# Transposing DMAs issued from ScalarE's queue instead of SyncE's, and VectorE's load wait placed behind the odd band

## What was changed

The turns leave SyncE's program. ScalarE issues the turn of group g+1 in its step g, directly behind the rounding of the odd band, and waits for that group's split of f there; the first turn is issued before the loop. SyncE keeps the loads and the stores. VectorE's wait for a load moves from ahead of the odd band's rest to behind it.

```diff
--- before.py
+++ after.py
@@ -218,6 +218,8 @@
         t_done = sem("t_done")
         windows_read = sem("windows_read")
         sp_paced = sem("sp_paced")
+        act_paced = sem("act_paced")
+        dve_paced = sem("dve_paced")
         odd_done = sem("odd_done")
         even_done = sem("even_done")
         oh_ready = sem("oh_ready")
@@ -285,17 +287,6 @@
             START = 16 * (AHEAD - GROUPS)
             sp.sem_inc(y_stored, START)
 
-            def transpose(g, j, first=False):
-
-                sl = small_slot(j)
-                sp.wait_ge(fl_ready, g + 1)
-                sp.sem_inc(sp_paced, 1)
-                if not first:
-                    sp.wait_ge(windows_read, g - 1)
-                    sp.sem_inc(sp_paced, 1)
-                sp.dma_start_transpose(ft[:, sl, :, :].rearrange("p a (q c) -> p (a q) c", c=CM),
-                                       fp[:, :, :].rearrange("p a m -> p (a m)")).then_inc(t_done, 16)
-
             def store(k, loads=True, earlier=True):
 
                 sp.wait_ge(y_added, Y_START + y_no(k + 1, 1))
@@ -317,8 +308,6 @@
 
             def step(n, j, plain):
                 g = group_no(n, j)
-                if plain or g + CONV_LEAD < CHUNKS:
-                    transpose(g + CONV_LEAD, j + CONV_LEAD)
                 if plain or g > 0:
                     loads = plain or g - 1 < CHUNKS - AHEAD
                     store(g - 1, loads, plain or g > 1)
@@ -329,8 +318,6 @@
                 for j in range(GROUPS):
                     step(n, j, plain)
 
-            for j in range(CONV_LEAD):
-                transpose(j, j, first=True)
             image(0, False)
             with sp.Fori(1, N - 2) as n:
                 image(n, True)
@@ -529,6 +516,15 @@
                 nc.scalar.activation(o_hi[:, :, to, :], band_columns(b), ACT.Copy,
                                      scale=o_scale[:, 0:1]).then_inc(oh_ready, 1)
 
+            def transpose(g, j):
+                act.wait_ge(fl_ready, g + 1)
+                if not isinstance(g, int) or g >= CONV_LEAD:
+
+                    act.wait_ge(windows_read, g - 1)
+                act.sem_inc(act_paced, 1)
+                act.dma_start_transpose(ft[:, small_slot(j), :, :].rearrange("p a (q c) -> p (a q) c", c=CM),
+                                        fp[:, :, :].rearrange("p a m -> p (a m)")).then_inc(t_done, 16)
+
             def step(n, j, here, there, final=False):
                 g = group_no(n, j)
                 lead, rounds = g + CONV_LEAD, not (final and j + ROUND_LEAD >= GROUPS)
@@ -538,6 +534,8 @@
                 round_band(even_bank, EVEN)
                 act.wait_ge(odd_done, g + 1)
                 round_band(odd_bank, ODD)
+                if not (final and j == GROUPS - 1):
+                    transpose(g + 1, j + 1)
                 if j == NORM_FROM and not final:
                     square_deviations(n + 1)
                 if rounds:
@@ -576,6 +574,7 @@
             round_f(0)
             act.wait_ge(first_loaded[2], 16)
             round_x(2, 2 * CHUNK, range(CT))
+            transpose(0, 0)
             make_f(1)
             make_gf(1)
             round_f(1)
@@ -741,10 +740,11 @@
                 if norms and j == NORM_FROM:
                     norm_deviations(n + 1)
                 rest_of_band(even_bank, EVEN, even_split(g))
+                rest_of_band(odd_bank, ODD, odd_split(g))
                 if stats_on:
 
                     dve.wait_ge(x_loaded, loaded(image_ahead, k))
-                rest_of_band(odd_bank, ODD, odd_split(g))
+                    dve.sem_inc(dve_paced, 1)
                 if norms and j == NORM_FROM:
                     norm_variance(n + 1)
                 if stats_on:
```

## The program it belongs to

```python
x = groupnorm(x)[32 groups]                       # x: 32 x 512 x 56 x 56, f32; the residual keeps the raw x
f = relu(einsum('nchw,oc->nohw', xn, W_conv) + b_conv)           # 512 -> 128 channels
g = relu(xn.mean((2, 3)) @ W_conv.T + b_conv)
kern1 = (g * wk  + bk ) * wck  + bck              # 5x5 depthwise, per image and channel
kern2 = (g * wk2 + bk2) * wck2 + bck2             # 3x3 depthwise, dilation 2
y1 = einsum(dwconv(f, kern1), W_fuse) + b_fuse    # 128 -> 256 channels
y2 = einsum(dwconv(f, kern2), W_fuse) + b_fuse
out = x + concat(y1, y2)
```

## Baseline

| | |
|---|---|
| median of 3 runs | 1969.35 us (1968.22 to 1969.76) |
| profiled execution, its time | 1969.91 us |
| its span | 1968.1 us |
| busy share: PE, PEld, DVE, ACT, POOL | 90%, 79%, 69%, 64%, 75% |
| share of the 16 DMA engines | 90.0% |
| granted TensorE clock, mean | 0.984 |
| band matmuls, first and last start | 55.2 and 1956.6 us |
| a turn, from issue to landing | 3.9 / 4.0 / 6.0 us (least, median, most) |

### Profiler output for the unedited kernel

One profiled execution on the slowest core, in us unless ns is written; L12 is line 12 of the kernel. 1 busy time (PEld: TensorE's weight loads), 2 busy tenths in 40 slices (PEclk: granted clock), 3 DMA queues, 4 the chain that ended last, 5 costly groups with the idle time before them and its releaser, 6 DMA issues.

```text
span 1968.1 us, 56953 instructions
## 1 busy us (share of the span) xinstructions
PE 1772.9 (90%) x19630; PEld 1549.0 (79%) x19630; DVE 1358.3 (69%) x2200; ACT 1269.1 (64%) x2179; POOL 1477.3 (75%) x1485
## 2 busy tenths in 40 slices
PE   1889999999999999999999999999999999999997
PEld 1777788787788877887877887887887877888886
DVE  7567677766677666676676676666777666777654
ACT  1656666666666666666666666666666666666673
POOL 5777777777777777777777877777777778777783
PEclk9999999999999999999999999999999999999999
DMA  7689999999989899899999999989999899999866
GB/s 243 167 232 267 267 270 279 276 260 266 267 260 300 257 263 271 260 263 290 269 270 264 263 270 283 265 260 268 264 290 265 261 270 263 262 299 266 262 186 195
DMA packets 646003, 514.49 MB, mean 261 GB/s; under 512 B 416224, under 2 KB 645856, under 8 KB 645984
## 3 DMA queue, kind: packets, MB, share of 16 engines
q1 hardware_dynamic: 645984, 514.25, 90.0%
HBM read 205.92 MB, written 205.52 MB: 209 GB/s over the span
## 4 chain that ended last, share of the span: by engine, by line
DMA 35%; PE 19%; POOL 16%; SPq 10%; issue 10%; ACT 5%; DVE 3%; POOLq 1%; ACTq 1%; DVEq 0%
DMA x_ring<-in_x_dram 34%; POOL x_lo L373 7%; POOL fp L380 6%; SPq L296 4%; PE y_banks L793 4%; SPq L309 3%; ACT x_hi L505 3%; PE y_banks L794 3%; PE y_banks L795 3%; POOL wn L410 2%; PE even_bank L848 2%; ACT fp L526 2%; DVE o_lo L720 2%; PE even_bank L849 2%; PE even_bank L850 2%
## 5 line engine op out<-in xcount | busy, mean ns | idle before, releaser
L373 POOL TENSOR_TENSOR x_lo<-x_ring,x_hi 128x448 fp32r<-128x448 f32 x896 | 928.9, 1067 | 315.8 <-ACT x_hi L505 315.6
L730 DVE SCALAR_TENSOR_TENSOR x_ring<-y_banks,bfuse,x_ring 128x896 f32 (+3 forms) x512 | 521.4, 1029 | 247.6 <-PE y_banks L795 245.2
L610 DVE BATCH_NORM_STATS2 stats<-x_ring 128x6 f32 (+1 forms) x896 | 512.7, 613 | 2.0 <-DMA x_ring<-in_x_dram 2.0
L380 POOL TENSOR_TENSOR fp<-f_pair,fp 128x896 f16<-128x896 f32 x224 | 425.8, 1901 | 92.2 <-ACT fp L526 92.2
L793 PE MATMUL y_banks<-o_hi,wfuse_hi 128*128 128x448 f32 x898 | 365.5, 407 | 87.7 <-DVE o_lo L720 85.1
L505 ACT ACTIVATE x_hi<-x_ring 128x448 fp32r (+1 forms) x896 | 444.1, 568 | 0.0
L848 PE MATMUL even_bank<-band_hi,ft 128*128 128x96 f16 (+3 forms) x3136 | 412.4, 204 | 34.9 <-DMA ft<-fp 34.9
L849 PE MATMUL even_bank<-band_lo,ft 128*128 128x96 f16 (+3 forms) x3136 | 409.9, 203 | 0.0
L850 PE MATMUL even_bank<-band_hi,ft 128*128 128x96 f16 (+3 forms) x3136 | 407.9, 202 | 0.0
L529 ACT ACTIVATE o_hi<-even_bank,o_scale 128x448 fp32r<-128x448 f32 x224 | 141.8, 633 | 411.7 <-PE even_bank L850 407.5
L848 PEld LDWEIGHTS even_bank<-band_hi,ft 128*128 128x128 f16 x3136 | 301.0, 99 | 131.5 <-issue 84.1
(11 more groups left out here) (106 smaller groups left out, 2723.8 us busy)
## 6 DMA issues: line engine op xcount, KB each, us to landing
x_ring<-in_x_dram SPq DMA_DIRECT2D x224, 896.0 KB, 6.4
out_dram<-x_ring SPq DMA_DIRECT2D x224, 896.0 KB, 4.7
ft<-fp SPq DMA_TRANSPOSE x224, 4.0
wconv_raw<-in_L_conv_W_conv_dram SPq DMA_DIRECT2D x1, 256.0 KB
wfuse_raw<-in_L_conv_W_fuse_dram SPq DMA_DIRECT2D x1, 128.0 KB
bfuse<-in_L_conv_b_fuse_dram SPq DMA_DIRECT2D x2, 0.5 KB
taps_row<-in_L_conv_wck_dram SPq DMA_DIRECT2D x2, 0.0 KB
taps_row<-in_L_conv_bck_dram SPq DMA_DIRECT2D x2, 0.0 KB
```

The costliest lines, as they stand in the source:

```text
L373: pool.tensor_tensor(x_lo[:, s, t, 0:CHUNK], x_ring[:, t, bass.ds(at, CHUNK)], x_hi[:, s, t, 0:CHUNK].bitcast(F32), ALU.subtract).then_inc ...
L380: pool.tensor_tensor(fp[:, 1, :], f_all, fp[:, 0, :], ALU.subtract).then_inc(fl_ready, 1)
L610: ins = nc.vector.bn_stats(stats[:, t, bass.ds(BN * k, BN)], x_ring[:, t, bass.ds(at, CHUNK)])
L730: ins = nc.vector.scalar_tensor_tensor(xs, y_halves[:, h, :, lo:hi], bfuse[:, h:h + 1], xs, ALU.add, ALU.add)
```

## Forecast, written ahead of the run

The prediction took a new loop through three queues as the bound: at least 61.9 us per image against 59.4, 78 us more over some 31 images, shaded to 66. It predicted 2035 us, range 1970 to 2070.

## On the chip

Run time went up by 29.0%.

The changed kernel takes 2540.43 us (median of 4 runs, 2534.15 to 2545.69) against 1969.55 us: 1.290 times as long, with a 95% interval from 1.287 to 1.293. That is 571 us more, far outside the predicted range, though on the predicted side.

The account below looks back on a forecast made before the run.

Parts of the forecast that it names:

- the landing: From a turn's issue to its data arriving: claimed hidden, 4.0 us against the 4.8 us that ScalarE works meanwhile.
- The prediction's loop: ScalarE waits for the split, issues the turn, rounds x; GpSimd subtracts and splits f; the next turn waits for that split.
- at least 61.9: Least time in us per image of seven groups: 6 x 8.34 + 11.9, against 59.4 before the change.
- The ordinary group: Loop in a group that makes no weights: 6.72 us from rounding to split's end, plus issue and handovers, 8.34 us.
- the issue: Time a turn's issue holds the issuing engine: taken as 1.42 us, from 1.30 to 1.53 us on SyncE.
- the handovers: Two handovers between engines in each pass of the loop, estimated at 0.2 us in all.
- The group that makes the next weights: Loop in the group preparing the next image's weights: 10.28 us from rounding to split's end, 11.9 us in all.
- the 78 us of its sum: Added time over some 31 images at 2.5 us each; shaded to 66 us because handovers and the turn's cost were uncertain.
- Up to 85 us of TensorE's waits: TensorE's waits for the odd band's rest, held back by VectorE's load wait: up to 85 us could come back.
- the turn would hold ScalarE only 0.3 us: Rival: loop falls to 7.2 us, below TensorE's work; time near 1885 us. Faster by over 0.2% was given 0.19.

## Review

### Why the prediction was right in its direction and wrong in its size

**The main cause was missed.** The step that failed is the landing, which the prediction put at nothing: it said that a turn's landing is hidden, at 4.0 us against the 4.8 us that ScalarE works meanwhile. It carried the landing time of the old order into a new one; in the new order the landing took 7.3 us (median of all turns). Before, SyncE issued each turn ahead of the next store and load; no turn came less than 3 us behind one. The change let the store and load go as soon as results were there, and put the turn behind the odd band, mostly within 2 us after them. Such a turn took 3.6 us to issue and landed after 8.3 us (medians of those under 1 us behind one). Holding each store and load back until the turn was out, with nothing else altered, brought the landing to 4.0 us and the time from 2540.4 to 2135.0 us: 405 of the 571 us are this order. The turns' own queue isn't the cause: with the turns issued by SyncE on the one queue, but at the late moment behind the load, the kernel took 2365.9 us, 404 more than with them ahead of the pair on that queue (1962.2), and a turn close behind a load landed after 7.7 us.

The Trainium skill, "DMA: Bandwidth & Descriptors", section "Issuing engines are not separate DMA queues", says that DMAs run on the same 16 DMA engines and interleave whichever engine started them. The traces fit both halves where the pair was issued within 0.5 us behind the turn: the packets of the two queues moved mixed, with shares of 62.2% and 23.4% of the same 16 engines' time, and the turn landed after 10.5 us. Where the turn came behind the pair, no mixing is seen at first: for more than 4 us after the turn's issue began only the store's and load's packets moved. Since that issue itself took 3.41 us, this doesn't show whether the turn's packets were held back or not yet made.

**The late turn is paid for several times.** It delays the next in three ways. The bands need the landed turn, the rounding of the odd band needs the bands, and the following turn stands behind that rounding, which came last in the stretch read. In 153 of the 224 groups the next turn went out within 0.3 us of the end of its split of f instead: that split comes late because the longer issue holds ScalarE ahead of the rounding of x, and because f can't be rounded into the single buffer before the turn has landed, for which ScalarE waited 192.9 us. TensorE's wait for turns rose from 34.9 to 382.2 us; after such a wait of 2.92 us it ran a stretch at a granted clock of 0.52, close to its lower level of 1.2 GHz, so that the two bands took longer too. Its busy time rose by 192 us for the same matmuls. These are parts of one chain and aren't to be added up.

**The loop was right in kind, and too short.** The prediction's loop (the turn holds ScalarE, which then rounds x, GpSimd subtracts and splits f, and the next turn waits for that) was seen in every kernel that had it: with turns landing in 4.0 us it makes 2135.0 us at full traffic and 2139.2 us with a quarter of it, against 1847.8 us with that quarter and the turns back on SyncE. The prediction added 66 us for it and came to 2035; with the order put right the kernel still took 166 us more than before, so the loop alone would have gone beyond the predicted range. By the first and last band matmul that is 64.6 us per image, where the prediction had at least 61.9.

Its terms, one by one. The ordinary group was put at 8.34 us; it measured 8.70 in the stretch read, and medians of 8.6 to 8.9 over the images: the issue was put at 1.42 us, the middle of the least and the median of its rows, and took 1.55, the handovers at 0.2 and took 0.40.

The group that makes the next weights was put at 11.9 us; it measured 13.25 in the stretch read. There the small square of the deviations stands behind the turn, TensorE waited 2.35 us for it, and, counted from the rounding of x, f came 1.4 us and the rounded weights 1.0 us later than before the change: from the rounding of x to the split's end 11.1 us passed, where 10.28 were read before the change. The prediction had added the turn's duration once and nothing for that detour. It also overlooked that this group already took 12.5 us from turn to turn before the change (median), more than its 11.9. And the 78 us of its sum were shaded to 66, away from what was measured.

**The gain was nearly nothing.** Up to 85 us of TensorE's waits were to come back from VectorE's moved wait. Alone it gave 0.4% (1962.2 against 1970.2 us): VectorE waited 347.3 us for the loads one instruction later. That the turn would hold ScalarE only 0.3 us, the way to a faster kernel, didn't happen in any run; from ScalarE the least was 1.31 us.

### What to carry to other kernels

A program that issues several DMAs in order also decides which one finds the DMA engines empty. Before a small DMA that the next step waits for is moved to another queue, see what will be issued in the 3 us ahead of it and right behind it, and keep it ahead of the large ones, with a gate if need be. A little ahead isn't enough: with the pair 0.04 to 0.5 us behind it a turn landed after some 10 us, with the pair 1.4 us or more behind it after about 4. A landing time is a property of the order it was measured in.

An instruction that blocks on another engine's result, put ahead of work which that engine needs, closes a loop; add up the loop, and look once more at what small work stands behind the blocked place.

### What the hardware showed that was not expected

The issue of a turn isn't of one length: 1.3 to 2.0 us (medians of the groups of turns) where no store or load was issued in the 3 us before or just behind, 3.6 us (median) less than 1 us behind one from ScalarE, and 5.3 us behind one from SyncE. Nor does a turn need a pair ahead of it to be slow: a pair issued less than 0.5 us behind it made it land after some 10 us. In the stretch shown the rate of the store and load fell too, from 350 to some 100 to 200 GB/s, while the turn was issued. Both point to something that issues and transfers share; no run here separated that from the wait for the transfers themselves, and why the turn's packets come behind the pair's even on another queue stays open.
